# Selective scan on eight cores: Softplus from ScalarE's table, the norms' root moved to ScalarE, and another table of exchanged states

**Profile.** The page is one execution under the profiler, slowest core; times in us unless marked ns, Lnnn a source line. Parts: engine busy times, 40 slices in busy tenths (PEclk is TensorE's granted clock), DMA queues, the critical chain, the costliest instruction groups (busy, mean ns, idle before and its releaser), DMA issues.

```text
span 1825.1 us, 22876 instructions; the slowest of 8 cores (1815.3 to 1825.1 us)
## 1 busy us (share of the span) xinstructions
PE 1420.6 (78%) x7034; PEld 1078.3 (59%) x7034; DVE 1726.8 (95%) x1971; ACT 1350.2 (74%) x2513; POOL 1634.5 (90%) x824
## 2 busy tenths in 40 slices
PE   7899988987787788888878877776667677767767
PEld 5687766766565556666556655554445455555556
DVE  1779999999999999999998999999999999999996
ACT  2677888878667888888988776765555677788776
POOL 0388999999999999999999999999999899999995
PEclk9788899998889999998998887786556677777788
DMA  3564555565455555567556555564545555555551
GB/s 97 155 205 167 177 191 178 195 198 196 174 194 202 185 171 189 194 202 192 184 176 211 178 192 198 171 200 166 178 166 177 186 189 166 178 195 183 182 187 51
DMA packets 102253, 327.46 MB, mean 179 GB/s; under 512 B 35798, under 2 KB 53344, under 8 KB 69364
## 3 DMA queue, kind: packets, MB, share of 16 engines
q1 hardware_dynamic: 99124, 321.66, 53.5%
q10 hardware_dynamic: 3008, 4.36, 0.8%
HBM read 302.92 MB, written 23.07 MB: 179 GB/s over the span
## 4 chain that ended last, share of the span: by engine, by line
POOL 32%; issue 27%; DVE 23%; PE 9%; ACT 7%; DMA 2%; DVEq 0%; POOLq 0%; SPq 0%; ACTq 0%
POOL hc L1620 21%; DVE h L1465 16%; DVE u_bank L1458 6%; POOL decay L1607 4%; PE y_bank L646 3%; POOL dt L1592 3%; POOL dtx L1602 2%; ACT decay L1130 2%; PE post_bank L656 2%; ACT gated L1205 1%; ACT u_bank L1150 1%; PE pre_bank L690 1%; DMA h<-in_dw_rep 1%; POOL rstd L1574 1%; DMA bc_rows<-bc_scratch 1%
## 5 line engine op out<-in xcount | busy, mean ns | idle before, releaser
L1620 POOL TENSOR_TENSOR hc<-h,bc_rows 128x1024 f32<-128x1024 f32 x512 | 1202.2, 2363 | 149.2 <-DVE h L1465 120.0
L1465 DVE TENSOR_TENSOR_SCAN h<-decay,carry,u_bank 128x512 f32<-128x512 f32 x726 | 891.6, 1277 | 0.2 <-ACT carry L1144 0.2
L646 PE MATMUL y_bank<-ident,hc 128*128 128x128 f32 x4096 | 659.5, 316 | 277.3 <-POOL hc L1620 241.8
L646 PEld LDWEIGHTS y_bank<-ident,hc 128*128 128x128 f32 x4096 | 552.5, 163 | 450.0 <-POOL hc L1620 346.7
L1130 ACT ACTIVATE decay<-dt,A 128x512 f32<-128x512 f32 x836 | 553.7, 715 | 108.8 <-DVE h L1465 107.4
L1458 DVE TENSOR_TENSOR u_bank<-dtx_bank,bc_rows 128x512 f32<-128x512 f32 x836 | 536.6, 694 | 5.2 <-DMA bc_rows<-bc_scratch 4.2
L1607 POOL TENSOR_TENSOR decay<-dtx,bc_rows 128x1024 f32<-128x1024 f32 x94 | 222.5, 2367 | 10.1 <-DMA bc_rows<-bc_scratch 10.1
L1465 DVE TENSOR_TENSOR_SCAN h<-u_bank,carry,decay 128x512 f32<-128x512 f32 x170 | 208.2, 1272 | 14.8 <-issue 12.8
L1150 ACT ACTIVATE u_bank<-dt,A 128x512 f32<-128x512 f32 x188 | 128.6, 688 | 100.0 <-DVE h L1465 99.6
L656 PE MATMUL post_bank<-x_halo,conv_w 128*128 128x256 f32 x504 | 134.5, 418 | 14.2 <-ACT xi L1044 11.2
L1465 DVE TENSOR_TENSOR_SCAN h<-decay,u_bank 128x512 f32<-128x512 f32 x110 | 127.7, 1203 | 11.8 <-ACT carry L1144 11.8
(11 more groups left out here) (188 smaller groups left out, 1488.0 us busy)
## 6 DMA issues: line engine op xcount, KB each, us to landing
bc_rows<-bc_scratch SPq DMA_DIRECT2D x254, 1024.0 KB, 5.4
xi<-xi_scratch SPq DMA_DIRECT2D x24, 512.0 KB, 7.4
z_in<-z_scratch SPq DMA_DIRECT2D x16, 512.0 KB, 6.1
z_scratch<-z_out SPq DMA_DIRECT2D x29, 256.0 KB, 6.8
xi_scratch<-xi SPq DMA_DIRECT2D x16, 256.0 KB, 6.7
xi_scratch<-xi_out SPq DMA_DIRECT2D x16, 256.0 KB, 6.8
x_in<-in_x SPq DMA_DIRECT2D x15, 256.0 KB, 6.8
out<-result SPq DMA_DIRECT2D x15, 256.0 KB, 2.8
```

The costliest lines, as they stand in the source:

```text
L646: return mm(out, in_, ident[:, :], is_transpose=True, start=start, stop=True, skip_group_check=True)
L1465: V.tensor_tensor_scan(h[:, n % RING, a, way], rows[0], rows[1], 0.0 if st.fresh else carry[:, n, a:a + 1], ALU.mult, ALU.add).then_inc(do ...
L1620: G.tensor_tensor(hc[:, n % RING, :, :], h[:, n % RING, :, :], bc_rows[:, n % C_RING, 1, :].rearrange("p (a n) -> p a n", a=1).broadcast_t ...
```

**Starting point.**

- time, median of 3 runs: 1826.24 us (1822.83 to 1835.56)
- span of the profiled execution, slowest core: 1825.1 us
- span, all cores: 1815.3 to 1825.1 us
- VectorE (DVE) busy: 1726.8 us, 95%
- GpSimd (POOL) busy: 1634.5 us, 90%
- TensorE (PE) busy: 1420.6 us, 78%
- ScalarE (ACT) busy: 1350.2 us, 74%
- VectorE scans on plain states of continued windows, L1465: 726 x 1277 ns = 891.6 us
- VectorE u multiplies, L1458: 836 x 694 ns = 536.6 us
- GpSimd `hc`, L1620: 512 x 2363 ns = 1202.2 us
- GpSimd `hc` waiting for VectorE's scans: 120.0 us, 56 times, longest 61.4 us
- ScalarE `u_bank` exponentials (L1150) waiting for scans: 99.6 us, 136 times

**Task.**

```python
dt = softplus(einsum(low_ranks, dt_proj_w) + dt_proj_b)
A = -exp(A_log)
def step(hs, inp):
    x_t, dt_t, B_t, C_t = inp
    dA = exp(dt_t[..., None] * A[None])
    hs = hs * dA + (dt_t * x_t)[..., None] * B_t[:, :, None, :]
    return hs, einsum('bkcn,bkn->bkc', hs, C_t)
y = y_forward + y_backward          # with Ds * xs added in each
y = ln(y) * silu(z)                 # ln: (x - mean) / sqrt(var + 1e-6) * w + b
y = ln(conv1x1(y, out_proj_w))
out = conv1x1(y, fc2_w) + x
```

**Modification.**

- dt: instead of Abs, Relu, Exp and Ln on ScalarE and a sum on GpSimd, ScalarE copies the first half out of PSUM with its bias, then runs Softplus on each half. The Softplus table is loaded before that and the table of Ln and Exp after it, in every step.
- dtx: one GpSimd multiply over both halves instead of two.
- The norms' reciprocal root: Ln and Exp on ScalarE instead of a power on GpSimd.
- The states exchanged in a step and the slots in which GpSimd makes their u come from a table by step: 5 states in steps 1 to 8 and 17 to 24, 4 in the others from 9 on. Before, a step had 2 to 4.
- The first two loads of `bc_rows` go out on SyncE's queue instead of ScalarE's.

```diff
@@ -91,11 +91,19 @@
 PAIRS = STATES // 2
 
 
-EXCHANGED_EARLY = ((2, 15), (8, 4), (11, 8))
-EXCHANGED = ((4, 0), (6, 3), (8, 5), (11, 8))
-EXCHANGED_POST = ((4, 0), (6, 2), (9, 5))
-EXCHANGED_ALONE = ((4, 0), (6, 3), (8, 5), (11, 8))
-EXCHANGED_POST_ALONE = ((7, 3), (10, 7))
+EXCHANGED = (
+    (range(1, 7), ((2, 14), (5, 1), (8, 4), (11, 7), (13, 9))),
+    (range(7, 9), ((2, 14), (5, 1), (8, 4), (10, 6), (12, 8))),
+    (range(9, 10), ((2, 14), (6, 2), (10, 6), (13, 9))),
+    (range(10, 17), ((4, 0), (7, 3), (9, 5), (14, 10))),
+    (range(17, 18), ((2, 14), (5, 1), (8, 4), (10, 6), (14, 10))),
+    (range(18, 21), ((2, 14), (5, 1), (8, 4), (10, 6), (12, 8))),
+    (range(21, 24), ((2, 14), (5, 1), (8, 4), (10, 6), (13, 9))),
+    (range(24, 25), ((2, 14), (6, 2), (9, 5), (11, 7), (13, 9))),
+    (range(25, 26), ((2, 14), (6, 2), (10, 6), (12, 8))),
+    (range(26, 32), ((2, 14), (7, 3), (11, 7), (13, 9))),
+)
+DTX_SLOT, FIRST_DTX_SLOT = 11, 12
...
@@ -180,13 +189,7 @@
 
 def exchanged(s):
 
-    if s == 0:
-        return ()
-    if UNITS[s][0] is not None:
-        return EXCHANGED_EARLY
-    if UNITS[s][1] is None:
-        return EXCHANGED_POST_ALONE if s // WINS % DIRS else EXCHANGED_ALONE
-    return EXCHANGED_POST if s // WINS % DIRS else EXCHANGED
+    return next((states for steps, states in EXCHANGED if s in steps), ())
 
 
 def is_swapped(s, n):
...
@@ -584,6 +582,10 @@
                 at = 2 * (m % C_PAIRS)
                 src = bc_dram[s1 % 2:s1 % 2 + 1, 2 * m:2 * m + 2, :, :].broadcast_to((P, 2, 2, WIN))
                 sp.dma_start(bc_rows[:, at:at + 2, :, :], src).then_inc(s_bc[m % C_PAIRS], 16)
+
+            sp.wait_ge(s_setup_dve, SETUP_DVE)
+            for m in (0, 1):
+                load_bc(0, m)
 
             def step(st):
 
...
-            def dt_linear(s1, a, bank=pre_bank):
-
-                act.wait_ge(s_dtp, 2 * s1 + a + 1)
-                if a == 0:
-
-                    wait(act, s_dt, HALVES * s1)
-                run(dt_exp[:, a, :], bank[:, :], ACT.Abs, bias=dt_b[:, a:a + 1]).then_inc(s_abs, 1)
-                run(dt_lin[:, a, :], bank[:, :], ACT.Relu, bias=dt_b[:, a:a + 1]).then_inc(s_lin, 1)
-
-            def dt_softplus(s1):
-
-
-                act.wait_ge(s_abs, 2 * s1 + 2)
-                run(dt_exp[:, :, :], dt_exp[:, :, :], ACT.Exp, scale=-1.0).then_inc(s_e, 1)
-                act.wait_ge(s_e, s1 + 1)
-                run(dt_exp[:, :, :], dt_exp[:, :, :], ACT.Ln, bias=1.0).then_inc(s_ln, 1)
+            def copy_first_half(s1):
+
+                act.wait_ge(s_dtp, 2 * s1 + 1)
+                run(dt_lin[:, :], pre_bank[:, :], ACT.Identity, bias=dt_b[:, 0:1]).then_inc(s_lin, 1)
+
+            def softplus_halves(s1):
+
+                act.wait_ge(s_lin, s1)
+                run(dt[s1 % 2][:, 0, :], dt_lin[:, :], ACT.Softplus).then_inc(s_dt, 1)
+                act.wait_ge(s_dtp, 2 * s1 + 2)
+                run(dt[s1 % 2][:, 1, :], pre_bank[:, :], ACT.Softplus, bias=dt_b[:, 1:2]).then_inc(s_dt, 1)
 
...
+            def inverse_root(i, p, variance, scale):
+
+                run(var_eps[i][:, :], variance, ACT.Ln, bias=eps[:, 0:1], scale=scale).then_inc(s_ve[i], 1)
+                act.wait_ge(s_ve[i], p + 1)
+                wait(act, s_norm[i], p)
+                run(rstd[i][:, :], var_eps[i][:, :], ACT.Exp, scale=-0.5).then_inc(s_rstd[i], 1)
+
             def sum_squares(i, buf, p):
 
 
...
 
                 act.wait_ge(s_mom[i], BLOCKS * (by_vector_until(i, p) + 1))
                 wait(act, s_shift[i], p)
-                run(var_eps[i][:, :], moments[i][:, :, 1], ACT.Identity, bias=eps[:, 0:1]).then_inc(s_ve[i], 1)
                 run(negated[i][:, :], moments[i][:, :, 0], ACT.Copy, scale=-1.0).then_inc(s_neg[i], 1)
+                inverse_root(i, p, moments[i][:, :, 1], 1.0)
 
             def normalize(i, buf, p):
 
...
             for a in range(HALVES):
-                dt_linear(0, a, (pre_bank, post_bank)[a])
-            load_bc(0, 0, 0)
-            load_bc(0, 0, 1)
+                act.wait_ge(s_dtp, a + 1)
+                run(dt[0][:, a, :], (pre_bank, post_bank)[a][:, :], ACT.Softplus, bias=dt_b[:, a:a + 1]).then_inc(s_dt, 1)
             nc.scalar.preload_act_table_set(LN_EXP_SET)
-            dt_softplus(0)
+            decays(0, 0)
             for a in (1, 0):
                 fill_dtx(0, a)
-            for n in (0, 1):
-                decays(0, n)
+            decays(0, 1)
 
             def step(st):
...
-                    if n in ((7, 8) if st.first else (3, 4)) and not st.last:
-                        dt_linear(s + 1, n - (7 if st.first else 3))
+                    if n == (7 if st.first else 3) and not st.last:
+                        copy_first_half(s + 1)
                     if st.first:
                         if n == 2:
                             nc.scalar.preload_act_table_set(SILU_SET)
...
-                    if st.early is not None:
-                        if n == (9 if st.first else 5):
+                    if n == (9 if st.first else 5) and not st.last:
+                        if st.early is not None:
                             nc.scalar.preload_act_table_set(SILU_SET)
                             silu_hidden(st.early, post_bank)
-                            nc.scalar.preload_act_table_set(LN_EXP_SET)
+                        nc.scalar.preload_act_table_set(SOFTPLUS_SET)
+                        softplus_halves(s + 1)
+                        nc.scalar.preload_act_table_set(LN_EXP_SET)
+                    if st.early is not None:
                         if n == (10 if st.first else 7):
...
             G = nc.gpsimd
 
-            def inverse_root(i, p):
-
-                pool.wait_ge(s_ve[i], p + 1)
-                wait(pool, s_norm[i], p)
-                G.tensor_tensor(rstd[i][:, :], var_eps[i][:, :], minus_half[:, :], ALU.pow).then_inc(s_rstd[i], 1)
+            def norm_shift(i, p):
+
                 pool.wait_ge(s_neg[i], p + 1)
                 pool.wait_ge(s_rstd[i], p + 1)
                 G.tensor_tensor(shift[i][:, :], negated[i][:, :], rstd[i][:, :], ALU.mult).then_inc(s_shift[i], 1)
...
-            def dt_sum(s1, par, a):
-
-                if a == 0:
-                    pool.wait_ge(s_ln, s1 + 1)
-                    pool.wait_ge(s_lin, 2 * s1 + 2)
-                G.tensor_tensor(dt[par][:, a, :], dt_exp[:, a, :], dt_lin[:, a, :], ALU.add).then_inc(s_dt, 1)
-
-            def dt_times_x(s1, par, a):
-
-                if a == 0:
-                    pool.wait_ge(s_xi_in, xi_in_count(s1))
-                    if s1 < DIRECT:
-                        pool.wait_ge(s_xia, 2 * s1 + 2)
-                    wait(pool, s_fill, HALVES * s1)
-                pool.wait_ge(s_dt, HALVES * s1 + a + 1)
-                G.tensor_tensor(dtx[:, a, :], dt[par][:, a, :], xi[par][:, a, :], ALU.mult).then_inc(s_dtx, 1)
+            def dt_times_x(s1, par):
+
+                pool.wait_ge(s_xi_in, xi_in_count(s1))
+                if s1 < DIRECT:
+                    pool.wait_ge(s_xia, 2 * s1 + 2)
+                wait(pool, s_fill, HALVES * s1)
+                wait(pool, s_su, swapped_before(STATES * s1))
+                pool.wait_ge(s_dt, HALVES * (s1 + 1))
+                G.tensor_tensor(dtx[:, :, :], dt[par][:, :, :], xi[par][:, :, :], ALU.mult).then_inc(s_dtx, 1)
+
             def make_u(s, n):
 
                 pool.wait_ge(s_bc[n // 2 % C_PAIRS], 16 * (2 * s + n // C_RING + 1))
-                pool.wait_ge(s_dtx, HALVES * (s + 1))
+                pool.wait_ge(s_dtx, s + 1)
                 G.tensor_tensor(decay[:, n % RING, :, :], dtx[:, :, :],
                                 bc_rows[:, n % C_RING, 0, :].rearrange("p (a n) -> p a n", a=1).broadcast_to((P, HALVES, WIN)),
                                 ALU.mult).then_inc(s_su, 1)
@@ -1623,15 +1605,11 @@
                     for s1, n1 in made_after(st.s, n):
                         make_u(s1, n1)
                     if st.post2 and n == 7:
-                        inverse_root(1, st.p2)
+                        norm_shift(1, st.p2)
                     if st.post1 and n == (7 if st.last else 10):
-                        inverse_root(0, st.p1)
-                    first_dt = 10 if st.first else 8
-                    if not st.last and n in (first_dt, first_dt + 1):
-                        dt_sum(st.s + 1, 1 - st.parity, n - first_dt)
-                    first_dtx = 12 if st.first else 10
-                    if not st.last and n in (first_dtx, first_dtx + 1):
-                        dt_times_x(st.s + 1, 1 - st.parity, n - first_dtx)
+                        norm_shift(0, st.p1)
+                    if not st.last and n == (FIRST_DTX_SLOT if st.first else DTX_SLOT):
+                        dt_times_x(st.s + 1, 1 - st.parity)
                     if st.post2 and n == 1:
                         gate(st.p2, 1)
                     if st.last and n in (10, 11):
```

More of the change, by code:

```diff
@@ L105 @@
 SILU_SET = "silu_and_others"
+SOFTPLUS_SET = "softplus"
 class Step:
```

(46 more changed lines are left out.)

**Forecast.** VectorE was taken to bound the kernel where the change acts. From 1826 us, 50 for multiplies and 4 for the start came off and 6 for waits were added: 1778 us, range 1755 to 1806 us.

**After the run.** The kernel now needs 1.5% less time.

The changed kernel takes 1799.37 us (median of 4 runs, 1797.23 to 1804.56) against 1828.28 us of the kernel before in the same comparison. The ratio is 0.9851, 95% interval 0.982 to 0.9882: faster by 1.5%, or by the ratio 27 us (22 to 33). In some executions the cores of one die take over 1% longer at a lower granted clock; the ratios leave them out.

What follows compares the result with a forecast made beforehand.

Steps and rivals of the forecast that it cites:

- VectorE bounds the kernel, and an exchanged state saves it 1.09 us: VectorE, busy 1726.8 of 1825.1 us: 46 more exchanged states each drop a pair of u multiplies, 50 us off.
- ScalarE's and GpSimd's totals are unchanged: GpSimd gains 109 us of u, loses 79 of dt sums and 31 of powers; ScalarE's per-step passes and loads balance.
- The start becomes shorter by about 4 us: Ahead of the first scan, the dt and root chain stands bare and becomes shorter by about 4 us.
- I allow 6 us for waits of one on the other: GpSimd, level with VectorE in steps with five exchanged states: 6 us added for waits between these two engines.
- The rival, that the 55 loads fall in front of exchanged states' exponentials: ScalarE: 55 added table loads, 70.6 us, delay exponentials; VectorE waits for nearly all, 1838 us; slower by over 1%: 0.04.
- The other rival, GpSimd setting the pace: GpSimd sets the pace everywhere and its unchanged load leaves the time near 1826 us; chance of within 1%: 0.09.

**Why the time fell inside the range, and which wait the prediction had wrong.**

Main cause. The kernel became faster because VectorE has 46 pairs of u multiplies fewer: 53.7 us less work on the engine that bounds it. About half of that came back as waits for ScalarE, whose exponentials for exchanged states came late: VectorE's waits that end with such an exponential rose from 15 to 45 us, and all its waits within the steps by 26 us (means over the cores). The change took 27 us off (ratio 0.9851). With the Softplus and root part alone, the kernel was 0.9% slower; adding the new table of exchanged states to it made it 2.4% faster (1.009 to 0.9851), which is the gain.

- Direction and range: faster was forecast, with 1778 us and 1755 to 1806 us; 1799.37 us lies in the upper part. The forecast gain of 48 us was measured at 27. In the mean of the cores of the two profiled executions the account closes: 53.7 us of work and 3.6 us of the start less, 26 us of waits more, and the span fell by 30.5 us (by 26.4 on the slowest core).
- "VectorE bounds the kernel, and an exchanged state saves it 1.09 us": right. 46 states saved 53.7 us, 1.17 us each; the 50 us of the forecast were a little low.
- "ScalarE's and GpSimd's totals are unchanged": right (1350.2 to 1345.5 us and 1634.5 to 1629.1 us), and of no help, since a total doesn't tell when an engine is late.
- "The start becomes shorter by about 4 us": right, 3.6 us to the first scan in the median of the cores.
- "I allow 6 us for waits of one on the other", of VectorE and GpSimd: this is the step that failed, in size and in the engine. Inside the 32 steps VectorE's waits rose by 26 us in the mean of the cores. They were for ScalarE and not for GpSimd. With the added table loads left out (and Abs in place of Softplus) the changed kernel took 1780.5 us, 26 us less by the ratios. With the copy of the dt projection placed behind the exponentials of state 5 from step 7 on, it took 1780.75 and 1786.59 us (two executions alone), and steps 18 to 23 fell from 52.5 to 50.8 us each with no work taken away. The two were not tried together, so what both would give isn't known.
- The rival, that the 55 loads fall in front of exchanged states' exponentials, was named with 66 us of waits and given 4 chances in 100 of making the kernel slower. Its mechanism is at work, at 26 us (about 15 to 37). With the old table of exchanged states the loads cost 35 us (about 24 to 45) and made that kernel slower than the one before. The intervals overlap, so it isn't shown that the new table softens the loads. What it moves is the place. In steps 18 to 23 of the old table the loads stand behind state 6's exponentials, one plain state ahead of the exchanged state 8, which waits 12.5 us in sum; in the new table they stand behind state 5's, two plain states ahead, and state 8 doesn't wait. But state 8 of steps 1 to 6 waits 7.0 us in place of 2.6, and state 7 of steps 26 to 30 waits 10.2 us in place of 0.6. The Trainium skill, "ScalarE: Activation LUTs", section "What ACT_TABLE_LOAD costs", gives 1283 ns for a load and another 1380 ns of drain. This trace agrees on the first (1283 ns) and not on the second: a load begins 0.02 us after the instruction ahead of it has ended and the Softplus begins 0.01 us after the load; the measurement decides.
- The other rival, GpSimd setting the pace: with the new table of states but the old dt path and powers, GpSimd had 1738 us of work and the kernel took 1910.88 us. So the new table needed the rest of the change. That run doesn't part GpSimd's load from the old path's two copies in ScalarE's queue; how much is due to each stays open. With the old table, the new dt path and root gained 1.0% over the kernel before once their table loads were left out (1809.52 us), and lost 0.9% with them.

Why ScalarE is late although it is idle a quarter of the time: its queue is in order. A plain state's decays may be made up to two states ahead (7 us), so a block of 4 to 6 us on ScalarE can hide. An exchanged state's exponentials go into a bank that the scan just before has read; in an undisturbed state ScalarE idles 0.5 us between the two of them, and each 0.69 us pass must end within one scan of 1.26 us. Each exchange thus turns VectorE work into a deadline for ScalarE. The more exchanges a step has, the more of the waits and table loads in ScalarE's queue have such a deadline behind them.

**What to carry to other kernels.**

Moving work off the bounding engine is worth its length only where the engine that now serves it just in time has no blocking instruction or long block queued ahead of that place; look at the queue order there, not at the busy share. An in-order queue's wait is itself a load: put an instruction that waits for a third engine behind the urgent ones, and check who waits for its result in every kind of step, since the same move gained 1.7 us a step here and lost 6 us a step there. Judge the parts of a change by a two-by-two of runs: here each part alone was slower than the kernel before, by 0.9% and 4.1%, and together they were 1.5% faster. A third factor can hide in a part: the first was 1.0% faster without its table loads.

**What the runs showed of the hardware that was not expected.**

The time of a core went with TensorE's granted clock, although TensorE is idle a fifth of the time. Spans and mean granted clocks of after's cores:

```profile
core 1: 1798.7 us, clock 0.842
...
core 7: 1772.1 us, clock 0.861
```

In the profiled execution of the kernel before all cores lay within 10 us, here they lie 27 us apart. In twenty executions of the kernel before the distance was 5 to 22 us, in four of the changed kernel 21 to 27 us. So the spread is larger now but not new: in one execution of the kernel before a core took 1835.9 us at a clock of 0.805 and another 1813.7 us at 0.858. Step 26 took 57.9 us on core 1 and 53.6 us on core 7 with the same VectorE work (52.07 us). In its first 20 us the granted clock was 0.73 and 0.95, and the projection that ScalarE's copy waits for took, in core 1 and then in core 7 (count | busy us, mean ns | idle before):

```profile
L692 PE MATMUL pre_bank<-low_rows,dt_w 16*128 16x512 f32 x4 | 4.1, 1136 | 0.0
```

```profile
L692 PE MATMUL pre_bank<-low_rows,dt_w 16*128 16x512 f32 x4 | 2.2, 640 | 0.0
```

These are the two levels, 1.2 and 2.4 GHz: the clock was at the half while these four ran in core 1, and at the full in core 7. The matmul stands ahead of ScalarE's copy, which waited for it before the change too (56.5 us), and the copy ahead of an exchanged state's exponentials. That the clock is the cause of the spread was read from traces and not tried. The kernel with Softplus and root alone had its slowest core (1849.4 us) at a clock of 0.824 with the median core's span at 1828.1 us, so part of its timed loss may be of the same kind.
